# Biases kept out of the look-up rows of a four-layer graph network, and fewer scattered row writes in its third layer

## What was changed

The node network keeps the table rows free of the two later biases and makes a second copy, `nn_final`, with them for `out`. The relation layer no longer subtracts them on VectorE. It adds them to its result inside the product instead: a matmul of ones by three bfloat16 parts of the bias sum starts each accumulation. Its steps are in a new order on TensorE, VectorE and ScalarE, with six gather buffers instead of four, and it scatters nothing to `out`. The attention layer scatters its gathered source rows (`x_src`, now five buffers) to `out`, four scatters a group instead of six and behind the next gathers, without `al_spare`; rows of destination nodes are still written by the last layer. For the first group, products and softmax stand ahead of the next groups' rows.

```diff
@@ node_network, sync
+            def store_final(t):
+                sp.wait_ge(final_ready, t.g + 3)
+                sp.dma_start(in_dram(out, t), on_chip(final, t.slot(2), t)).then_inc(final_out[t.slot(2)], 16)
...
                 sp.dma_start(in_dram(agg0, t), on_chip(x1, b, t)).then_inc(x1_out[b], 16)
                 if t.ahead(XB).exists():
                     load(t.ahead(XB))
-                sp.dma_start(in_dram(out, t), on_chip(x1, b, t)).then_inc(x1_out[b], 16)
...
+                store_final(before)
+                sp.wait_ge(x1_out[before.slot(2)], before.round(2) * 16 + 16)
                 sp.sem_inc(stored, 1)
@@ node_network, vector
+            def finish(t):
+
+                b = t.slot(2)
+                dve.wait_ge(x1_ready, t.g * 2 + 4)
+                dve.wait_ge(final_out[b], t.round(2) * 16)
+                dve.tensor_tensor(final[:, b, :, :], x1[:, b, :, :],
+                                  F.late[:, 0, :].unsqueeze(1).to_broadcast([P, G, D]), ALU.add) \
+                   .then_inc(final_ready, 1)
...
                 if t.ahead(2).exists():
                     mix(t.ahead(2))
+                if not (isinstance(t.g, int) and t.g == 0):
+                    finish(t.ahead(-1))
                 dve.wait_ge(x_shifted, t.g + 1)
-                dve.wait_ge(x1_out[b], t.round(2) * 32)
+                dve.wait_ge(x1_out[b], t.round(2) * 16)
+                dve.wait_ge(final_ready, t.g + 1)
                 for c in range(2):
                     dve.wait_ge(o_mm, t.g * 2 + c + 1)
                     dve.tensor_tensor(x1[:, b, 2 * c:2 * c + 2, :], x[:, t.r, 2 * c:2 * c + 2, :], p_o[c][:, :, :],
                                       ALU.add).then_inc(x1_ready, 1)
@@ relation_layer
-    RB = 4
+    RB = 6
@@ relation_layer, gpsimd
-            def store(t):
-                pool.wait_ge(rows_ready, t.g * 2 + 2)
-                pool.sem_inc(passed, 1)
-                i = t.g * G
-                pool.indirect_dma_start(out[:, :], IOA(C.put[:, i:i + 1], 0), C.x_own[:, i, :], None,
-                                        bounds_check=N - 1, oob_is_err=False).then_inc(put, 16)
+            def fetch_own(i):
+                pool.indirect_dma_start(C.x_own[:, i, :], None, x1_dram[:, :], IOA(C.own[:, i:i + 1], 0),
+                                        bounds_check=N - 1, oob_is_err=False).then_inc(C.own_in, 16)
 
             for t in steps[0:RB]:
                 fetch(t)
-            for i in range(C.NT - C.LATER * G, C.NT):
-                pool.indirect_dma_start(C.x_own[:, i, :], None, x1_dram[:, :], IOA(C.own[:, i:i + 1], 0),
-                                        bounds_check=N - 1, oob_is_err=False).then_inc(C.own_in, 16)
             for t in steps:
                 if t.ahead(RB).exists():
                     fetch(t.ahead(RB))
-                store(t)
-            pool.wait_ge(put, 16 * NG)
+                if 2 <= t.g < 2 + C.LATER * G:
+                    fetch_own(C.NT - C.LATER * G + t.g - 2)
 
@@ relation_layer, vector
                 b = t.slot(RB)
                 dve.wait_ge(x_in[b], 16 * G * t.round(RB))
-                dve.tensor_tensor(x[:, b, :, :], x[:, b, :, :], late_sum[:, :].unsqueeze(1).to_broadcast([TE, G, D]),
-                                  ALU.subtract).then_inc(x_ready, 1)
-                dve.wait_ge(x_ready, t.g + 1)
                 norm.statistics(dve, t.g, t.slot(2), x[:, b, :, :])
-                norm.scales(dve, t.g, t.slot(2))
...
+            def split_late():
+
+
+                dve.memset(ones_b[:, :], 1.0)
+                dve.memset(late_parts[:, :], 0.0).then_inc(late_ready, 1)
+                dve.wait_ge(late_in, 32)
+                dve.tensor_tensor(late_sum[:, :], late[:, 0, :], late[:, 1, :], ALU.add).then_inc(late_ready, 1)
+                dve.wait_ge(late_ready, 2)
+                left = late_sum[:, :]
+                for k in range(3):
+                    dve.tensor_copy(late_cut[:, k, :], left).then_inc(late_ready, 1)
+                    dve.wait_ge(late_ready, 3 + 2 * k)
+                    at = 32 * k
+                    if k < 2:
+                        dve.tensor_tensor(late_rest[:, k, :], left, late_cut[:, k, :], ALU.subtract)
+                        left = late_rest[:, k, :]
+                    dve.tensor_copy(late_parts[at:at + 1, :], late_cut[at:at + 1, k, :]).then_inc(late_ready, 1)
+                    dve.wait_ge(late_ready, 4 + 2 * k)
 
...
             for t in steps:
                 b = t.slot(2)
                 for c in range(DC):
                     dve.tensor_tensor_scan(run[:, b, c, :], same[:, b, :], p_t[b][c][:, 0:GE],
                                            run[:, 1 - b, c, GE - 1:GE], ALU.mult, ALU.add).then_inc(run_ready, 1)
+                if t.g == 0:
+                    statistics(steps[2])
                 if t.ahead(2).exists():
-                    statistics(t.ahead(2))
-                add_own(t)
+                    norm.scales(dve, t.ahead(2).g, b)
+                if t.ahead(3).exists():
+                    statistics(t.ahead(3))
+                add_own(t, 0)
                 if t.ahead(2).exists():
                     weigh(t.ahead(2))
+                add_own(t, 1)
@@ relation_layer, scalar
-            prepare(steps[0])
-            mask(steps[0])
-            prepare(steps[1])
+            for t in steps[0:2]:
+                root(t)
+                rows(t)
+                mask(t)
+            root(steps[2])
             for t in steps:
-                if t.ahead(1).exists():
-                    mask(t.ahead(1))
                 if t.ahead(2).exists():
-                    prepare(t.ahead(2))
+                    mask(t.ahead(2))
+                    rows(t.ahead(2))
+                if t.ahead(3).exists():
+                    root(t.ahead(3))
@@ relation_layer, tensor
-            turn(steps[0])
+            for t in steps[0:2]:
+                spread(t)
+                turn(t)
             pe.wait_ge(w_in, 16)
             pe.wait_ge(flag_ready, 2)
+            pe.wait_ge(late_ready, 8)
             for t in steps:
-                if t.ahead(1).exists():
-                    turn(t.ahead(1))
+                if t.ahead(2).exists():
+                    spread(t.ahead(2))
                 pe.wait_ge(run_ready, t.g * 2 + 4)
                 for c in range(2):
                     if t.g >= 1:
                         pe.wait_ge(rows_ready, t.g * 2 + c - 1)
                     for jj in range(2):
                         j = 2 * c + jj
+                        pe.matmul(p_o[c][:, jj, :], ones_b[:, :], late_parts[:, :], start=True, stop=False)
                         for k in range(DC):
                             mm = pe.matmul(p_o[c][:, jj, :], run[:, t.slot(2), k, j * TE:(j + 1) * TE], w[:, k, :],
-                                           start=(k == 0), stop=(k == DC - 1))
+                                           start=False, stop=(k == DC - 1))
                     mm.then_inc(o_mm, 1)
+                if t.ahead(2).exists():
+                    turn(t.ahead(2))
@@ attention_layer
-    DB = 5
-    SPARE = 2 * (G - 1)
+    DB = 6
+    SB = 5
...
-        x_src = sb("x_src", [TE, 2, G, D])
+        x_src = sb("x_src", [TE, SB, G, D])
@@ attention_layer, sync
-            def load_spare(t):
-
-                if t >= 1:
-                    sp.wait_ge(spare_put, 16 * SPARE * t)
-                for k in range(2):
-                    at = (2 * t + k) * GE + TE
-                    sp.dma_start(spare[:, k, :, :], xc[at:at + GE - TE, :].rearrange("(j p) d -> p j d", p=TE)) \
-                        .then_inc(spare_in, 16)
-
-            load_spare(0)
...
-                if t >= 2:
-                    store(t - 2)
-                if t + 1 < NG:
-                    load_spare(t + 1)
-            store(NG - 2)
-            store(NG - 1)
+                store(t)
@@ attention_layer, gpsimd
             def fetch_src(t):
-                if t >= 2:
-                    pool.wait_ge(shifted, 2 * (t - 2) + 2)
+                r = t % SB
+                if t >= SB:
+                    pool.wait_ge(shifted, 2 * (t - SB) + 2)
+                    pool.wait_ge(src_put[r], 16 * G * (t // SB))
                 for j in range(G):
                     i = t * G + j
-                    pool.indirect_dma_start(x_src[:, t % 2, j, :], None, xc[0:2 * E, :], IOA(V["at_src"][:, i:i + 1], 0),
-                                            bounds_check=2 * E - 1, oob_is_err=False).then_inc(x_src_in[t % 2], 16)
-
-            def put_spare(t):
-                pool.wait_ge(spare_in, 32 * t + 32)
+                    pool.indirect_dma_start(x_src[:, r, j, :], None, xc[0:2 * E, :], IOA(V["at_src"][:, i:i + 1], 0),
+                                            bounds_check=2 * E - 1, oob_is_err=False).then_inc(x_src_in[r], 16)
+
+            def put_src(t):
+
+                r = t % SB
+                pool.wait_ge(x_src_in[r], 16 * G * (t // SB + 1))
```

(148 more changed lines are left out.)

3 lines of the change are left out of this document (removed).

## The computation

```python
h = relu(layernorm(x)); x = x + L0(h, ...)   # edge MLP, segment sum into nodes, node MLP
h = relu(layernorm(x)); x = x + L1(h, ...)   # relation layer
h = relu(layernorm(x)); x = x + L2(h, ...)   # attention layer
h = relu(layernorm(x)); x = x + L3(h, ...)   # last layer
...
def _L1_gnn_ref(x, edge_index, rel, weight, bias, alpha):
    w = alpha[rel, 0]
    support = x @ weight
    row, col = (edge_index[0], edge_index[1])
    out = segment_sum(w[:, None] * support[col], row)
    out = out + segment_sum(w[:, None] * support[row], col)
    return out + bias
...
def _L2_gnn_ref(...):
    h = (x @ W.T).reshape(n, H, D)
    alpha = (h[src] * a_src).sum(-1) + (h[dst] * a_dst).sum(-1) + (relu(edge_attr @ edge_W.T + edge_b) * h[dst]).sum(-1)
    alpha = leaky_relu(alpha, 0.2)
    attn = segment_softmax(alpha, dst)
    return segment_sum(h[src] * attn[..., None], dst) + bias
```

## Where the time went without the edit

| what | value |
|---|---|
| time before, median of 3 runs | 1631.92 us (1628.8 to 1633.67) |
| profiled execution, own time | 1625.48 us |
| its span | 1623.5 us |
| TensorE matmul busy | 1263.0 us, 78% |
| VectorE busy | 929.2 us, 57% |
| GpSimd busy | 968.9 us, 60% |
| ScalarE busy | 591.7 us, 36% |
| mean granted TensorE clock | 0.861 |
| attention layer: its first gather to the first gather of the last layer | 1130.72 to 1454.91 us |

### Profiler output for the unedited kernel

The page is one execution under the profiler, slowest core; times in us unless marked ns, Lnnn a source line. Parts: engine busy times, 40 slices in busy tenths (PEclk is TensorE's granted clock), DMA queues, the critical chain, the costliest instruction groups (busy, mean ns, idle before and its releaser), DMA issues. The chain is left out here.

```text
span 1623.5 us, 17706 instructions
## 1 busy us (share of the span) xinstructions
PE 1263.0 (78%) x4950; PEld 857.0 (53%) x4950; DVE 929.2 (57%) x2545; ACT 591.7 (36%) x1269; POOL 968.9 (60%) x740
## 2 busy tenths in 40 slices
PE   5993994999979999999998377774387777834673
PEld 3771773566656666666665255553133333324573
DVE  5874884444453444444442578873377667744594
ACT  2431442233323332333332223331354544415763
POOL 7307664887308773488871786642886766138367
PEclk8996997899999999999999578887688787956855
DMA  8984433455443556766662444432333343224133
GB/s 274 278 224 114 72 43 49 133 145 157 130 130 107 158 141 128 184 203 177 182 181 92 95 122 115 118 101 72 91 101 93 98 114 87 81 71 126 39 105 84
DMA packets 153579, 203.58 MB, mean 125 GB/s; under 512 B 70534, under 2 KB 108111, under 8 KB 153510
## 3 DMA queue, kind: packets, MB, share of 16 engines
q1 hardware_dynamic: 70932, 136.44, 27.2%
q0 software_dynamic: 80064, 60.07, 18.0%
q10 hardware_dynamic: 2514, 6.30, 1.1%
HBM read 107.04 MB, written 98.25 MB: 126 GB/s over the span
## 5 line engine op out<-in xcount | busy, mean ns | idle before, releaser
L1246 PE MATMUL nn_p_o<-nn_w,nn_hid 128*128 128x256 f32 x1248 | 281.4, 384 | 10.9 <-ACT nn_hid L1179 10.9
L1228 PE MATMUL nn_p_h<-nn_h_t,nn_w 128*128 128x512 f32 (+1 forms) x640 | 278.8, 589 | 0.9 <-DVE nn_h_t L1140 0.9
L1246 PEld LDWEIGHTS nn_p_o<-nn_w,nn_hid 128*128 128x128 f32 x1248 | 235.2, 191 | 49.8 <-issue 18.1
L1228 PEld LDWEIGHTS nn_p_h<-nn_h_t,nn_w 128*128 128x128 f32 x640 | 121.4, 192 | 135.5 <-issue 133.3
L348 POOL DMA_INDIRECT rec_by_node<-rc_rec,rc_rank x80 | 99.3, 1241 | 92.2 <-DVE rc_rank L341 59.3
L155 ACT ACTIVATE nn_std<-nn_mean_var,eps_col 128x4 f32<-128x4 f32 x40 | 11.9, 297 | 359.7 <-DVE nn_mean_var L150 359.7
L1331 POOL DMA_INDIRECT rl_x<-agg,so_peer x80 | 106.7, 1334 | 56.5 <-issue 56.2
L1155 DVE TENSOR_TENSOR nn_x<-nn_x,nn_p_o 128x512 f32<-128x512 f32 x80 | 54.9, 687 | 146.4 <-PE nn_p_o L1246 141.3
L643 POOL DMA_INDIRECT agg<-em_rows,em_put_idx x40 | 82.8, 2069 | 91.0 <-issue 89.9
L1650 POOL DMA_INDIRECT out_x<-al_spare,so_put x60 | 79.9, 1331 | 79.3 <-issue 46.4
L1140 DVE COPY nn_h_t<-nn_p_t 128x512 f32<-128x512 f32 x40 | 27.7, 691 | 173.8 <-PE nn_p_t L1217 173.8
(11 more groups left out here) (293 smaller groups left out, 2534.3 us busy)
## 6 DMA issues: line engine op xcount, KB each, us to landing
agg<-nn_x SPq DMA_DIRECT2D x5, 4000.0 KB, 51.1
nn_x<-in_x SPq DMA_DIRECT2D x39, 512.0 KB, 5.3
nn_agg<-agg SPq DMA_DIRECT2D x39, 512.0 KB, 6.9
agg<-nn_x SPq DMA_DIRECT2D x39, 512.0 KB
out_x<-nn_x SPq DMA_DIRECT2D x39, 512.0 KB
x_by_record<-so_x_own SPq DMA_DIRECT2D x20, 500.0 KB
al_spare<-x_by_record SPq DMA_DIRECT2D x20, 375.0 KB
em_ef_t<-in_edge_attr_t ACTq DMA_DIRECT2D x10, 500.0 KB, 8.7
```

The source lines that it names most:

```text
L1228: mm = pe.matmul(p_h[k][:, 0:n], w1[:, c, k * P:(k + 1) * P], h_t[:, b, c, 0:n], start=(c == 0), stop=(c == DC - 1))
L1246: mm = pe.matmul(p_o[c][:, jj, :], hid[:, b, k, j * P:(j + 1) * P], w2[:, k, :], start=(k == 0), stop=(k == HC - 1))
```

## Measured

Run time went down by 5.2%.

The changed kernel took 1546.73 us (1546.19 to 1547.69) against 1631.92 us before: ratio 0.948, 95% interval 0.946 to 0.951.

A forecast was written before the change was run, and what follows sets the result against it. The prediction took the VectorE-TensorE exchange to bound the relation layer, and VectorE's wait for gathers behind GpSimd's held scatters to slow the attention layer. Gains of 22 + 26 + 6 = 54 us gave 1578 us, range 1552 to 1608 us.

The forecast's parts named there:

- twice its term: Relation layer: subtraction and most of the square-root wait leave VectorE's path, less TensorE's added matmuls; 22 us gained.
- the step that counted only what leaves VectorE's queue: Relation layer: 1.20 us of subtraction and most of 0.36 us of root wait a group, up to 31 us over 20 groups.
- The bias matmuls: Relation layer, TensorE: four more bfloat16 matmuls a group cost at least 0.9 us, partly inside its waits before products.
- The attention layer's steady pace: Attention layer: without `al_spare` VectorE's 4.1 us wait a group for gathered rows goes, 41 us over ten groups; counted 26 us.
- The first group scored ahead: Attention layer: scoring the first group ahead spares it the wait for four source gathers of 1.49 us; 6 us gained.
- 32 were forecast: Attention layer as a whole: 26 us from the gathered-rows wait and 6 us from the first group.
- 40 added operations: Node network: new adds of 1.20 us each, 48 us of work, counted as nothing because VectorE waits 146.4 us for TensorE.

## Review

### Why the prediction fell short: the relation layer gained more than twice its term

The main cause of the gain is the relation layer, 51.7 of the 79.2 us between the two profiles (234.7 to 183.0), and most of that is its new order on the engines, not the subtraction taken away. Three steps add up to it. Without subtraction and scatters, but in the old order, the layer took 216.2 us (the kernel 1588.11): 18.5 gained. With the old order and filler matmuls that kept TensorE at full clock it took 203.8 (the kernel 1570.08): 12.4 more, due to the clock. The new order, which keeps the clock up without filler, gave the last 20.7.

- **What the forecast priced in the relation layer, and what it left out.** It took the subtraction (1.20 us a group) and the wait for the square root (0.36 us) off VectorE's path, at most 31 us, and wrote 22 us. Taking the operation off was sized about right: with a subtraction of zeros put back the changed kernel took 1560.38 us and the layer 13.6 us more, of the 24 of the operations. What failed is the step that counted only what leaves VectorE's queue and not what changes place in it. The weighing (VectorE's scaling of the gathered rows, 1.1 to 1.6 us a group) went from behind the second add of the products to between the two adds, where TensorE is at work on the second half of the products. At full clock the old order needs 8.7 us a group (8.3 at the layer's end) and the new one 7.2. That is the scan with 2.4, the products with about 4.1 and the second add with 0.7: the weighing has left this loop. This is read from the two traces; the old order was put back as a whole and not step by step.

- **The clock.** The forecast had no term for cheaper products; it left them at what they took before, 485 ns a record. But that price was itself a result of the layer's order. The granted clock was 0.83 in the layer's middle before and 1.00 after, and the record 485 and 378 ns. In the old order without subtraction nine groups in a row had gaps of about 1.1 and 1.2 us in TensorE's work and took 1.6 to 1.9 us for four records of the first half, against 1.03 at the group's end; they stood about 10.3 us apart, and the groups of the old order just ahead of them, at full clock, 8.7. With the gaps filled by matmuls that nobody uses the clock was 1.00 and the layer 12.4 us shorter. The Trainium skill, page "TensorE: Matmul & The Clock Gate", section "HAM oscillation — how this bites in real kernels", describes a kernel in which a wait of 3 to 5 us for a DMA stands behind each burst of matmuls and each next burst starts at half rate. The trace agrees in the halving, but here gaps of a third of that length or less went with it, and the measurement decides.

- **The bias matmuls.** They were counted as at least 0.9 us a group. Left out, the quickest groups came 0.4 us closer, but the kernel took 1546.36 us, the same as with them, and the layer 183.2 us against 183.0. The clock in the layer's middle was 0.97 without them, so they don't account for its rise either.

- **The attention layer's steady pace.** The forecast read that VectorE's wait of about 4 us a group for the gathered rows would go, and took 26 us. The wait went to nothing, the pace from 28.5 to 23.8 us a group, and the time from the first weighted scan to the last shrank by 31.3 us. Of the 40.6 us that GpSimd stood in front of its scatters in six groups of the kernel before, some 11 are the 0.30 us of issue ahead of each; the rest is the wait for the copies in `al_spare`, to which the profile puts down eight of GpSimd's waits, 62.8 us over the whole layer. With the scatters back in front of the gathers, but without `al_spare`, the layer took 297.9 us against 297.0, so their place alone was not the cause. The two scatters fewer a group and the added source buffers were not tried apart from the copies.

- **The first group scored ahead.** It was to save 6 us. By the profiles it costs about that much: the attention layer took 291.4 us with the old order of the first group and 297.0 with the new one. ScalarE now makes the second group's rows behind the first group's projections, and on TensorE the first group's score matmul stands behind the turns of that second group. So VectorE waits 7.2 us for ScalarE's root and 7.4 us for the first scores; with the old order back it waited 5.5 us for the third group's gathered rows and 5.0 us for the scores. The whole times (1545.61 us with the old first group) are too spread to confirm it. That the attention layer as a whole gained 27.2 us where 32 were forecast is thus partly luck: the pace gave more than its term, and the first group took some of it back.

- **The node network.** The forecast counted nothing for 40 added operations, and the trace agrees: 646.0 us before and 644.5 after from 250 us to the relation layer, with VectorE's wait for TensorE shrinking from 146.4 to 105.2 us.

What stays open: how the 18.5 us divide between the subtraction, the scatters, the two more gather buffers and the layer's start and end in the old order was not tried. If the subtraction costs there what it costs in the new order, 13.6 us, about 5 us remain for the rest; that is an estimate. And why the clock fell in nine groups of the old order and not in the two ahead of them, with gaps as long, no run shows.

### What to carry to other kernels

When a change reorders a loop between two engines, write down the loop once per order (scan, products, add, weigh) and sum it, rather than only the operations that leave; an operation that moves beside the other engine's work can be as good as removed. A TensorE price taken from a stage with a granted clock under 1.00 is not a floor: closing the gaps ahead of it can give it back at full clock. And before scoring a group early, follow what its inputs stand behind in every other engine's queue.

### What was not expected of the hardware

Gaps of about 1.1 and 1.2 us in a group of 10.3 us went with a granted clock of 0.83 over nine groups in a row; with 16 filler matmuls a group in them it stayed at 1.00. Two groups of the same loop had gaps of 1.2 us twice and kept 1.00, so the length of the longest gap does not tell which it will be. And the records of the four bias matmuls, 0.286 us each, add up to 1.14 us a group, while without them the quickest groups were only about 0.4 us closer (6.8 against 7.2 us). In the trace the first product's record starts 0.11 to 0.16 us after the bias matmul's, so the durations of overlapped matmuls overstate what they cost.
